# One decoder layer on one core: an expert stage that fetches its rows by number, and discarded products ahead of four waits of the attention stage

## The chip, the core and the metric

The kernel runs as one program on one core of a Trainium2 chip. Times are device microseconds (us) of that core; of several runs the median is quoted. The profile is one execution of the program under the hardware profiler. Its engines are PE (matrix products; PEld is its weight loads), DVE (vector), ACT (activation functions), POOL (general), and SP, which only issues transfers. A product here reads weights that were loaded into PE beforehand and a moving operand whose columns stream through; results go to banks of PSUM, from which DVE and ACT read. PE's granted clock has two levels, 1.2 and 2.4 GHz; the profile gives it as a share of the higher one.

## The reference, cut to what matters

Batch of 8, 256 tokens each, width 256, 16 heads, fp32 throughout. Three blocks, each with a residual and a layer norm:

```python
x = _layernorm(x + _L0_attn_ref(x, ...))                   # a gate: statistics of q and k, a small conv, softmax over tokens, then v and a projection
x = _layernorm(x + _L0_xattn_ref(ctx_1024, ctx_1024, x))   # attention over ctx, its own two norms and a small MLP
x = _layernorm(x + _L0_ffn_ref(x, ...))                    # self attention and, as its MLP, experts:

attn_out = _mha(x, in_proj_w, in_proj_b, out_proj_w, out_proj_b)
x = _layernorm(x + attn_out, ln1_g, ln1_b)
gp = softmax(xt @ w_group + b_group); g_idx = argmax(gp); g_prob = max(gp)          # one of 4 groups
ep_sel = softmax(xt @ w_expert[g_idx] + b_expert[g_idx])                            # one of 2 experts in it
flat_e = g_idx * 2 + argmax(ep_sel); gate = g_prob * max(ep_sel)
h = relu(xt @ w1[flat_e] + b1[flat_e])             # 256 -> 512
y = h @ w2[flat_e] + b2[flat_e]                    # 512 -> 256
x = _layernorm(x + gate * y, ln2_g, ln2_b)
```

So each of the 2048 tokens needs one of 8 experts, and the outermost norm of the layer needs the token's own row (x4 below, the input of the third block) beside the row that the experts read (x5).

## The kernel before, in words

Three functions stand one after the other, with a barrier of all engines (`next_stage`) between them.

**`gate_stage`** computes the first block's gate for all 8 batch elements. Its PE transposes the tiles `g_x` of x with products against `ident`, and DVE and ACT work through the statistics. POOL fills a tile `blank` with zeros (in the last column the number 2048) and writes it over the whole DRAM buffer `xs_d`, 23 tiles of 128 rows of 514 numbers. SP also loads what the next stage needs, `chunk` among it.

**`attention_stage`** runs both attention blocks. The batch goes in 4 pairs, with two lanes l (0 and 1) of a pair interleaved; `attention(i, l, a, beside)` is one of 16 calls: layer a (0 the cross attention, 1 the self attention), lane l, pair i. A call has 8 rounds of scores in one orientation (`wide<-a_K,a_Q`, line 974, four products each), of which DVE takes the maxima (line 1342), then 8 rounds in the other orientation (`wide<-a_Q,a_K`), of which ACT takes the exponential (line 1192), and the products with the values (line 963). What else the layer needs (projections, norms, the MLP, the residuals) is hung beside the rounds of another lane's call: tables of numbers (`AT_PE`, `AT_DVE`, `AT_ACT`, `AT_POOL`, `AT_SP`) tell, for each engine, which step n of the pieces `first`, `middle`, `last`, `own` and `tail` stands beside which round, and `walk` writes them out in that order. Each engine executes its list in order. Four waits of PE's list matter here:

- at the head of a call, for `k_r` and `q_r`: a transfer has laid the keys and queries of the call into `a_K` and `a_Q`;
- `middle` n == 0 and `last` n == 0, for `cx_ok`: DVE has divided the context by its sums (`a_ao`, line 1377), whose transposes (`turn`, line 921, products against `ident`) come next;
- `middle` n == 6, for `ln1`: DVE has ended the norm of the attention's output (`a_x`, line 1330), whose transposes (line 921 again) come next.

A call whose rounds carry a `middle` is a middle call: there are eight, four for each lane. The other eight carry `first`, `last`, `own` or `tail`. Biases of the projections enter as a product of four rows, `a_bsplit` times `a_chunk_r`, both written by DVE at the start of the stage.

**`moe_stage`** sorts the tokens by expert. DVE computes for each token, out of one-hot rows `m_oh` and two products of PE, its place (`m_slot`) in a list in which each expert's part is filled up to a multiple of 128: 23 tiles (`TILES`), one expert each. Rows of 514 numbers (x5, x4, gate, token number) are gathered in `m_xr`, 16 tiles of them by 16 transfers of SP, and POOL scatters each into `xs_d` with an indirect transfer (line 1563). SP waits for all 16 (`xs_w`) and reads the 23 tiles back, six ahead. Then, for tile c:

- PE transposes the tile (`m_xs`, line 1604), adds the bias of the first product as a product of 16 rows, `m_sel` times `m_bs` (line 1610), multiplies by w1 (line 133, bank `pH`), transposes the result (`m_hb`, line 1629), adds the second bias likewise (line 1619) and multiplies by w2 (line 133, bank `pY`). The rows of w1 and w2 are picked by a register which `expert` loads from `texp_i` (line 1520).
- ACT moves the transposes out of PSUM, and `m_hb` with the relu.
- DVE adds gate times y to x5 (`m_z`, line 1768), takes its norm (1773 to 1782), adds x4 (`m_u`, 1789) and takes the last norm's statistics (1794 to 1806).
- POOL computes the two reciprocal roots (lines 1570 and 1574) and scatters the finished rows to the output by token number (line 1580); ACT makes them with the last scale and shift.

## Time and profile before

| what | us |
|---|---|
| median of 3 runs (931.59, 934.66, 926.28) | 931.59 |
| the profiled execution's own time | 925.8 |
| its span | 923.9 |
| of it `gate_stage` | 0 to 86.2 |
| of it `attention_stage` | 86.2 to 740.4 |
| of it `moe_stage` | 740.4 to 923.9 |
| mean granted clock of PE | 0.847 |

The span is what the engines' records cover, and everything below is in microseconds from its start. In a row of the timeline the first number is the start, the second the duration, "128x512 ... x8" the shape and how many such instructions follow each other, and brackets give the idle time of the engine before it and what ended that. The stage borders are read from the barriers in the timeline.

### The profile page before, as it was taken

Reading aid. Unit: us, or ns where it says so; the run is one execution under the profiler, and the core shown is the slowest. Engines: PE = TensorE matmul, PEld = TensorE weight load, DVE = VectorE, ACT = ScalarE, POOL = GpSimd, SP = SyncE. Lnnn points to the kernel's source line nnn. Section 1 sums busy time; section 2 is a strip of 40 time slices with the busy share of each in tenths; the row PEclk is TensorE's granted clock in tenths of the full one; section 3 lists DMA queues with packets and bytes.
Section 4 is the critical chain, followed back from the end, with each engine's and each line's share of the span. In section 5 each row is a group of like instructions: output and inputs, shape, how many; then the busy total and the mean of one; then the engine's idle time right before and its main releaser. Section 6 shows DMA issues by size and latency. Waiting matters only on the chain. (4 is left out here: it accounts for less than half of the span.)

```text
span 923.9 us, 11767 instructions
## 1 busy us (share of the span) xinstructions
PE 695.4 (75%) x4012; PEld 443.1 (48%) x4012; DVE 470.2 (51%) x1248; ACT 261.7 (28%) x397; POOL 182.5 (20%) x211
## 2 busy tenths in 40 slices
PE   3961577979888797887887978879786700999993
PEld 3750444555555454555545555545453400565652
DVE  1884354555646456475474655745555270144443
ACT  1110122404244140433422314324042200234342
POOL 1001602102021010202112202011010015034445
PEclk9995778879898797989979799988796755899997
DMA  9590623052321214422305043210422088212210
GB/s 268 165 297 26 223 61 69 2 115 37 73 54 48 69 30 88 77 53 41 81 30 115 2 80 77 53 35 3 80 45 50 12 275 305 55 58 76 74 56 14
DMA packets 66014, 77.87 MB, mean 84 GB/s; under 512 B 10758, under 2 KB 53459, under 8 KB 65832
## 3 DMA queue, kind: packets, MB, share of 16 engines
q1 hardware_dynamic: 51576, 54.17, 23.5%
q10 hardware_dynamic: 10512, 10.62, 5.3%
q0 software_dynamic: 3872, 12.37, 4.2%
q8 instruction: 32, 0.52, 0.3%
q14 instruction: 22, 0.18, 0.1%
HBM read 32.76 MB, written 19.57 MB: 57 GB/s over the span
## 5 line engine op out<-in xcount | busy, mean ns | idle before, releaser
L1342 DVE TENSOR_REDUCE a_nmax<-wide 128x4 f32<-128x1024 f32 x128 | 151.5, 1216 | 75.0 <-PE wide L974 74.4
L1192 ACT ACTIVATE a_E<-wide 128x1024 f32<-128x1024 f32 x128 | 123.4, 1016 | 24.5 <-PE wide L974 24.1
L856 POOL TENSOR_TENSOR a_rstd<-a_var,nhalf 128x2 f32<-128x2 f32 x40 | 27.9, 698 | 513.9 <-DVE a_var L1307 513.9
L133 PE MATMUL bank<-a_th,dw 128*128 128x256 f32 x320 | 107.4, 482 | 10.1 <-DVE a_x L1317 6.6
L974 PE MATMUL wide<-a_K,a_Q 48*128 48x256 f32 x512 | 76.5, 400 | 32.7 <-DMA a_Q<-a_stage 21.5
L1165 ACT ACTIVATE a_th<-bank 128x512 f32<-128x512 f32 x48 | 28.7, 597 | 207.7 <-PE bank L921 207.7
L133 PE MATMUL bank<-dw,a_th 128*128 128x256 f32 x320 | 87.1, 406 | 0.0
L133 PEld LDWEIGHTS bank<-a_th,dw 128*128 128x128 f32 x320 | 69.3, 233 | 35.7 <-issue 15.2
L974 PEld LDWEIGHTS wide<-a_K,a_Q 48*128 48x128 f32 x512 | 49.8, 247 | 73.9 <-issue 46.4
L974 PE MATMUL wide<-a_Q,a_K 50*128 50x256 f32 x512 | 62.9, 337 | 19.6 <-ACT a_E L1192 10.8
L133 PEld LDWEIGHTS bank<-dw,a_th 128*128 128x128 f32 x320 | 62.4, 205 | 27.4 <-ACT a_th L1165 10.1
L963 PE MATMUL bank<-a_E,a_va 128*32 128x256 f32 x1024 | 73.5, 408 | 0.0
L974 PEld LDWEIGHTS wide<-a_Q,a_K 50*128 50x128 f32 x512 | 39.3, 196 | 52.1 <-ACT a_E L1192 24.5
L1293 DVE TENSOR_TENSOR a_stage<-bank,a_stage 128x256 fp32r<-128x256 f32 x64 | 24.0, 416 | 76.6 <-ACT a_stage L1173 76.6
L1768 DVE SCALAR_TENSOR_TENSOR m_z<-wide,m_xs 128x256 f32<-128x256 f32 x23 | 11.1, 484 | 95.1 <-PE wide L133 95.1
L1364 DVE COPY a_cu<-bank 128x256 f32<-128x256 f32 x64 | 26.9, 421 | 42.4 <-PE bank L963 42.4
L133 PE MATMUL bank<-w,m_xT 128*128 x92 | 47.4, 639 | 0.0
L133 PE MATMUL wide<-m_w,m_hT 128*128 x184 | 45.9, 392 | 0.9 <-ACT m_hT L1657 0.9
L1203 ACT ACTIVATE a_mrow<-bank 8x256 fp32r<-8x256 f32 x32 | 11.9, 373 | 115.7 <-PE bank L1025 114.3
L963 PEld LDWEIGHTS bank<-a_E,a_va 128*32 128x32 f32 x1024 | 27.8, 113 | 25.3 <-issue 8.8
L1300 DVE BATCH_NORM_STATS2 a_bn<-bank 128x6 f32<-128x256 f32 x48 | 18.3, 423 | 36.8 <-PE bank L133 36.0
L133 PEld LDWEIGHTS wide<-m_w,m_hT 128*128 128x128 f32 x184 | 33.1, 189 | 7.5 <-issue 1.3
(256 smaller groups left out, 977.8 us busy)
## 6 DMA issues: line engine op xcount, KB each, us to landing
a_K<-a_stage SPq DMA_DIRECT2D x64, 128.0 KB, 3.5
a_Q<-a_stage SPq DMA_DIRECT2D x64, 128.0 KB, 5.3
xs_d<-g_blank POOLq DMA_DIRECT2D x1, 5911.0 KB, 28.5
m_xs<-xs_d SPq DMA_DIRECT2D x23, 257.0 KB, 2.7
w<-in_w_dram SPq DMA_DIRECT2D x1, 4096.0 KB
a_K<-a_stage ACTq DMA_DIRECT2D x32, 128.0 KB, 3.0
a_Q<-a_stage ACTq DMA_DIRECT2D x32, 128.0 KB, 4.8
x_d<-a_x SPq DMA_DIRECT2D x16, 256.0 KB, 4.8
```

The costliest lines, as they stand in the source:

```text
L133: last = pe.matmul(out, left[c], right[c], start=(start and c == 0), stop=(stop and c == n - 1))
L856: pool.tensor_tensor(rstd[l][:, :], var[l][:, :], nhalf[:, 0:T], ALU.pow).then_inc(rs_ok[l].s, 1)
L963: last = pe.matmul(bank[32 * h:32 * h + 32, 0:S], va[l][:, kt, HC * (h // 2) + 2 * g + h % 2, :], Ex[g % 2][:, kt, h, :], start=(kt == 0), ...
L974: last = pe.matmul(pW[r % 2][:, c * 512 + e * S:c * 512 + (e + 1) * S], left[l][part_, s, tok(t)], right[l][part_, s, :], start=True, stop ...
L1165: act.activation(halves(dst[l]), pT[l][:, :], ACT.Copy).then_inc(done[l].s, 1)
L1192: act.activation(Ex[g % 2][:, kt, :, :], pW[r % 2][:, :].rearrange("p (h s) -> p h s", h=4), ACT.Exp, scale=HD ** -0.5).then_inc(ex.s, 1)
L1203: act.activation(mrow[:, h, 0, :], pT[l][0:HC, h * S:(h + 1) * S], ACT.Copy).then_inc(mx_hi[l].s, 1)
L1293: last = dve.tensor_tensor(stage[l][:, x_, c, 1, :], bank[l][:, c * S:(c + 1) * S], stage[l][:, x_, c, 0, :].bitcast(F32), SU)
L1300: last = dve.bn_stats(bn[l][:, t, :], y(t))
L1342: dve.tensor_reduce(nmax[l][:, t, :].rearrange("p (h c q e) -> p h q c e", h=HALVES, c=C, q=2)[:, jj // 2, jj % 2, :, :], pW[r % 2][:, :]. ...
L1364: dve.tensor_copy(cu[:, g, :], (pT, pD)[g % 2][l][:, 0:S]).then_inc(cu_ok[l].s, 1)
L1768: dve.scalar_tensor_tensor(z[c % 2][:, :], pY[c % 2][:, 0:D], xs[c % XB][:, GATE:GATE + 1], xs[c % XB][:, 0:D], MM, AD).then_inc(z_ok, 1)
```

## The change

Two things are changed together.

**The expert stage.** `xs_d`, its blank rows and the 16 scatters go. `attention_stage` now stores x5 and x4 side by side into `xc_d`, one row of 512 numbers for each token, by token number. In `moe_stage` DVE writes, for each of the 16 groups of 128 tokens, a matrix `place` (which row of its tile a token goes to) and `want` (which tile, times token number, times gate, and the tile alone); 16 fp32 products of PE, `place` against the 69 columns of `want`, sum up into token numbers `ids`, gates and output numbers `oids` of all 23 tiles. POOL then fetches the rows of a tile with one indirect transfer (`gather`): nine ahead at first (`AHEAD` is 8), then one for each tile. The 16-row bias products go. Instead b1 and b2 lie on all 128 partitions (2 MB and 1 MB, read by SP), DVE adds them (`inner` and `first_a`), picking the expert's part by a register that DVE itself loads, and the relu moves to the eviction of the transposes on ACT. DVE's order within a tile is another. PE waits for w2 (`w_in`) only ahead of the first product with it.

**The attention stage.** `warm(bank, n)` issues n products of `ident` with a part of `dw` whose result is never read. One such stands ahead of the wait for `k_r` and `q_r` in each of the 16 calls (behind a wait for `ex`, by which the bank that it writes is free), two ahead of each wait for `cx_ok` (`middle` and `last`, 16 places), and four (lane 0) or two (lane 1) ahead of the wait for `ln1`. The copy that makes `chunk_r` moves from the start of this stage to the end of `gate_stage`.

```diff
@@ gate_stage
-            pool.memset(blank[:, 0:2 * D + 1], 0.0).then_inc(zero_ok, 1)
-            pool.memset(blank[:, 2 * D + 1:ROW].bitcast(I32), B * S).then_inc(zero_ok, 1)
-            pool.wait_ge(zero_ok, 2)
-            pool.dma_start(xs_d.rearrange("(p n) d -> p n d", p=P),
-                           blank[:, :].unsqueeze(1).to_broadcast([P, TILES, ROW])).then_inc(zero_out, 16)
...
+            dve.wait_ge(chunk_in, 16)
+            dve.tensor_copy(ahead["chunk_r"][:, :], chunk[:, :])
@@ attention_stage
+            sp.dma_start(b2[:, :, :], I["b2"].partition_broadcast(P)).then_inc(w1_in, 16)
...
+            def warm(bank, n):
+                for _ in range(n):
+                    pe.matmul(bank[:, 0:S], ident[:, :], dw[:, W_K, 0, :], start=True, stop=True)
...
                 beside(0)
+                pe.wait_ge(ex.s, ex.at(i, max(number(l, a) - 2, -1)))
+                warm(pW[0], 1)
                 for c in range(C):
                     pe.wait_ge(k_r[c][l].s, k_r[c][l].at(i, a))
                     pe.wait_ge(q_r[c][l].s, q_r[c][l].at(i, a))
...
                 if n == 0:
+                    warm(pW[0], 2)
                     pe.wait_ge(cx_ok[l].s, cx_ok[l].at(i, 0))
                     turn(l, ao, tr_ao)
...
                 elif n == 6:
+                    warm(pT[l], (4, 2)[l])
                     pe.wait_ge(ln1[l].s, ln1[l].at(i, 0))
                     turn(l, x2, tr_x2)
...
@@ moe_stage, SP
             sp.dma_start(cst[:, :], I["cst"].partition_broadcast(P)).then_inc(cst_in, 16)
+            sp.dma_start(b1[:, :, :], I["b1"].partition_broadcast(P)).then_inc(b_in, 16)
             sp.dma_start(w2[:, :, :, :], I["w2"].rearrange("e (c p) f -> p e c f", p=P)).then_inc(w_in, 16)
@@ moe_stage, POOL
-            for n in range(NT):
-                pool.indirect_dma_start(out=xs_d, out_offset=bass.IndirectOffsetOnAxis(ap=slot[:, n:n + 1], axis=0),
-                                        in_=xr[:, n, :], in_offset=None).then_inc(xs_w, 16)
+            def gather(c):
+                done(pool, u_ok, c - XB)
+                pool.indirect_dma_start(out=xs[c % XB][:, :], out_offset=None, in_=xc_d,
+                                        in_offset=bass.IndirectOffsetOnAxis(ap=ids[:, c:c + 1], axis=0)
+                                        ).then_inc(xs_in[c % XB], 16)
+
+            pool.wait_ge(id_ok, 1)
+            for c in range(AHEAD):
+                gather(c)
             for c in range(TILES + 4):
+                if there(c + AHEAD):
+                    gather(c + AHEAD)
@@ moe_stage, PE
+            for n in range(NT):
+                if n % 4 == 0:
+                    pe.wait_ge(place_ok, n // 4 + 1)
+                last = pe.matmul(bank[0][:, 0:3 * TILES], place[:, n, :], want[:, n, :, :].rearrange("p k c -> p (k c)"),
+                                 start=(n == 0), stop=(n == NT - 1))
...
-                    pe.matmul(pH[l][:, :], sel[:, c + 1, :], bs[:, 0:F], start=True, stop=False)
...
-                    pe.matmul(pY[l][:, 0:D], sel[:, c - 1, :], bs[:, F:], start=True, stop=False)
@@ moe_stage, ACT
-                    act.activation(hb[l][:, :], pH[l][:, :], ACT.Relu).then_inc(hb_ok, 1)
...
-                    act.activation(halves(hT[l]), pHT[l][:, :], ACT.Copy).then_inc(hT_ok, 1)
+                    act.activation(halves(hT[l]), pHT[l][:, :], ACT.Relu).then_inc(hT_ok, 1)
@@ moe_stage, DVE
+            for n in range(0, NT, 4):
+                dve.tensor_tensor(place[:, n:n + 4, :], line[:, :].unsqueeze(1).to_broadcast([P, 4, P]),
+                                  r16[4][:, n:n + 4].unsqueeze(2).to_broadcast([P, 4, P]), ALU.is_equal).then_inc(place_ok, 1)
...
+            def inner(c):
+                e = expert(dve, c)
+                done(dve, h_mm, c)
+                done(dve, h_tr, c - 2)
+                dve.tensor_tensor(hb[c % 2][:, :], pH[c % 2][:, :], b1[:, bass.ds(e, 1), :].rearrange("p o f -> p (o f)"), AD
+                                  ).then_inc(hb_ok, 1)
+
+            def first_a(c):
+                e = expert(dve, c)
+                done(dve, y_mm, c)
+                done(dve, z_ok, c - 2)
+                dve.tensor_tensor(y[c % 2][:, :], pY[c % 2][:, 0:D], b2[:, bass.ds(e, 1), :].rearrange("p o f -> p (o f)"), AD
+                                  ).then_inc(y_ok, 1)
```

How the lists of the engines change is seen at three places. First PE, in the list of `attention_stage`, from the transposes of the sums of one call (`a_cu`) over `middle` 0 to 3 into the next call's first score rounds. Before (line 921 is `turn`, `a_ao` and `a_x` its two uses):

```order
L1038 MATMUL bank<-ident,a_cu 128x128 x8
L921 MATMUL bank<-ident,a_ao 128x128 x4
L927 MATMUL bank<-a_q,ident 128x512
L133 MATMUL bank<-dw,a_th 128x256 x4
L974 MATMUL wide<-a_K,a_Q 128x256 x4
L921 MATMUL bank<-ident,a_x 128x128 x4
L974 MATMUL wide<-a_K,a_Q 128x256 x12
```

Now the same stretch, in a call of lane 1 (line 920 is `warm`):

```order
L1037 MATMUL bank<-ident,a_cu 128x128 x8
L920 MATMUL wide<-dw,ident 128x256 x2
L914 MATMUL bank<-ident,a_ao 128x128 x4
L924 MATMUL bank<-a_q,ident 128x512
L132 MATMUL bank<-dw,a_th 128x256 x4
L920 MATMUL wide<-dw,ident 128x256
L971 MATMUL wide<-a_K,a_Q 128x256 x4
L920 MATMUL bank<-dw,ident 128x256 x2
L914 MATMUL bank<-ident,a_x 128x128 x4
L971 MATMUL wide<-a_K,a_Q 128x256 x12
```

Three groups of products have come in, each just ahead of an instruction that waits, and nothing else has moved.

The second place is DVE in the steady tiles of `moe_stage`. Before, one tile:

```order
L1768 SCALAR_TENSOR_TENSOR m_z<-wide,m_xs 128x256
L1789 SCALAR_TENSOR_TENSOR m_u<-m_z,m_rstd,m_xs 128x256
L1773 BN_STATS m_bn<-m_z 128x6
L1794 BN_STATS m_bn<-m_u 128x6
L1777 BN_AGGR m_mv<-m_bn 128x2
L1798 BN_AGGR m_mv<-m_bn 128x2
L1806 SCALAR_TENSOR_TENSOR m_mr<-m_mv,m_rstd 128x1
L1781 TENSOR_SCALAR m_var<-m_mv 128x1
L1782 SCALAR_TENSOR_TENSOR m_z<-m_z,m_mv,m_gain 128x256
L1802 TENSOR_SCALAR m_var<-m_mv 128x1
```

Now the first two thirds of a tile (lines 1785 to 1794, the norm of `m_z`, follow); 1767 is `inner` and 1774 `first_a`:

```order
L1521 TENSOR_LOAD m_texp_i
L1521 ISA x2
L1767 ISA
L1767 TENSOR_TENSOR m_hb<-bank,m_b 128x512
L1801 SCALAR_TENSOR_TENSOR m_u<-m_z,m_rstd,m_xs 128x256
L1806 BN_STATS m_bn<-m_u 128x6
L1818 SCALAR_TENSOR_TENSOR m_mr<-m_mv,m_rstd 128x1
L1521 TENSOR_LOAD m_texp_i
L1521 ISA x2
L1774 ISA
L1774 TENSOR_TENSOR m_y<-wide,b 128x256
L1810 BN_AGGR m_mv<-m_bn 128x2
```

Two register loads and two operations stand new in each tile; the second half of the norm of tile c - 2 now lies among the work on tile c - 1.

The third is POOL, from the start of `moe_stage` into its loop. Before:

```order
L1554 AFFINE_SELECT m_low<-m_low 128x128
L1557 TENSOR_TENSOR m_bl<-m_bias,m_bs 8x768
L1563 DMA xs_d<-m_xr,m_slot 2944x514 x16
L1570 TENSOR_TENSOR m_rstd<-m_var,nhalf 128x1 x2
L1574 TENSOR_TENSOR m_rstd<-m_var,nhalf 128x1
```

Now:

```order
L1539 AFFINE_SELECT m_low<-m_low 128x128
L1544 DMA m_xs<-xc_d,m_ids 128x512 x9
L1558 TENSOR_TENSOR m_rstd<-m_var,nhalf 128x1
L1544 DMA m_xs<-xc_d,m_ids 128x512
L1558 TENSOR_TENSOR m_rstd<-m_var,nhalf 128x1
L1562 TENSOR_TENSOR m_rstd<-m_var,nhalf 128x1
L1544 DMA m_xs<-xc_d,m_ids 128x512
```

Sixteen scatters have become nine gathers ahead of the loop, and one more gather stands ahead of the roots of each tile up to tile 14.

## Rows read from the trace of the kernel before

**Rows 1.** Timeline of PE (first row) and DVE (second), `gate_stage` and after it.

```profile
23.14 0.66 PE L315 MATMUL wide<-ident,g_x 128*128 128x128 f32 x4 [4.52 <-DMA g_x<-in_x_dram]
...
91.18 0.92 DVE L1281 CAST a_chunk_r<-chunk 4x512 fp32r<-4x512 f32 x1 [4.95 <-issue]
```

**Rows 2.** DMA issues: tiles, queue, count, KB each, median us to landing.

```profile
xs_d<-g_blank POOLq DMA_DIRECT2D x1, 5911.0 KB, 28.5
...
m_w<-in_w_dram SPq DMA_DIRECT2D x1, 4096.0 KB, 24.5
```

**Rows 3.** Windows of `attention_stage`: length, busy us by engine, granted clock, DMA share, GB/s.

```profile
129.00:698.00 569.00, 469.97 (x3053) 294.53 (x3053) 309.98 (x694) 184.13 (x256) 88.45 (x87) 0.88 0.28 58
...
269.50:273.20 3.70, 3.70 (x10) 2.08 (x8) 0.00 (x0) 0.60 (x1) 0.00 (x0) 0.54 0.47 66
...
317.00:327.40 10.40, 9.69 (x38) 5.91 (x37) 6.97 (x8) 1.22 (x3) 0.27 (x1) 0.52 0.01 2
...
399.00:406.00 7.00, 6.93 (x25) 4.38 (x25) 5.88 (x10) 0.97 (x2) 0.00 (x0) 0.52 0.14 38
...
505.00:518.80 13.80, 11.95 (x45) 7.39 (x46) 9.60 (x11) 1.57 (x3) 1.27 (x1) 0.51 0.01 2
```

**Rows 4.** PE's waits by line: us in total, times, longest.

```profile
PE wide L974 <- DMA a_Q<-a_stage: 21.5, 11, 7.2
PE bank L921 <- DVE a_ao L1377: 20.0, 16, 1.3
```

**Rows 5.** Timeline of PE, middle calls of lane 0 and lane 1.

```profile
310.45 1.98 PE L133 MATMUL bank<-dw,a_th 128*128 128x256 f32 x8
...
315.96 0.66 PE L921 MATMUL bank<-ident,a_x 128*128 128x128 f32 x4 [2.50 <-DVE a_x L1330]
...
356.18 0.66 PE L921 MATMUL bank<-ident,a_x 128*128 128x128 f32 x4 [1.55 <-DVE a_x L1330]
```

**Rows 6.** Timeline of DVE, the maxima of the middle call of lane 0.

```profile
315.82 4.76 DVE L1342 TENSOR_REDUCE a_nmax<-wide 128x4 f32<-128x1024 f32 x4
...
326.63 2.36 DVE L1342 TENSOR_REDUCE a_nmax<-wide 128x4 f32<-128x1024 f32 x2 [1.30 <-PE wide L974]
```

**Rows 7.** The chain that ended last, ahead of the first tile: start, us, step.

```profile
779.20 3.07 DMA xs_d<-m_xr,m_slot
782.29 2.72 DMA m_xs<-xs_d
785.14 0.66 PE bank L1604 x2
```

**Rows 8.** Timeline of PE and DVE, start of `moe_stage`.

```profile
751.91 0.63 PE L1592 MATMUL wide<-m_oh,m_ones 128*128 128x128 f32 x2
...
758.70 0.29 DVE L1747 TENSOR_REDUCE m_r<-m_rank 128x16 f32<-128x128 f32 x1
759.11 0.34 DVE L1750 TENSOR_TENSOR m_cmp_t<-m_cst,m_ntile 128x184 f32<-128x184 f32 x1
```

**Rows 9.** Window of one steady tile, columns as in rows 3.

```profile
836.41:841.63 5.22, 5.22 (x21) 3.19 (x20) 2.32 (x11) 2.06 (x5) 2.28 (x3) 1.00 0.27 76
```

**Rows 10.** Timeline of PE, the two bias products of that tile.

```profile
836.41 0.49 PE L1610 MATMUL bank<-m_bs,m_sel 16*128 16x512 f32 x1
...
838.75 0.38 PE L1619 MATMUL wide<-m_bs,m_sel 16*128 16x256 f32 x1
```

**Rows 11.** Line 1520, PE's register loads: ns min/median/max, first and last start.

```profile
L1520 PEldq TENSOR_LOAD <-m_texp_i x46: 295/301/492, 785.8 to 905.2; - x46
L1520 PEldq FUSED_REGOPS  x46: 151/151/171, 786.4 to 905.6; - x46
L1520 PEldq SEQ_ASSERT  x46: 18/18/28, 786.6 to 905.8; - x46
```

**Rows 12.** Groups by line: busy us, mean ns of one, idle before, releasers.

```profile
L1563 POOL DMA_INDIRECT xs_d<-m_xr,m_slot x16 | 15.5, 969 | 18.7 <-DVE m_slot L1748 14.2 <-issue 4.6
...
L1293 DVE TENSOR_TENSOR a_stage<-bank,a_stage 128x256 fp32r<-128x256 f32 x64 | 24.0, 416 | 76.6 <-ACT a_stage L1173 76.6
...
L1425 DVE TENSOR_TENSOR a_va<-bank,rows 128x512 f32<-128x512 f32 x8 | 5.5, 692 | 2.7 <-PE bank L133 2.7
```

More of the change, by code:

```diff
@@ L39 @@
 TILES = NT + E - 1
-ROW = 2 * D + 2
+ROW = 2 * D
 QUADS = H // 4
@@ L181, in gate_stage @@
         prod = sb("prod", [P, T, D])
-        blank = sb("blank", [P, ROW])
         c12 = sb("c12", [P, 2])
@@ L627, in both @@
             return [sb(f"{name}{l}", shape, dt) for l in range(2)]
-        cin, x, pos, rows, brow, bfeat, chunk, part, wr = (
-            ahead[n] for n in "cin x pos rows brow bfeat chunk part wr".split())
-        chunk_r = sb("chunk_r", [2 * C, C * S], F32R)
+        cin, x, pos, rows, brow, bfeat, chunk_r, part, wr = (
+            ahead[n] for n in "cin x pos rows brow bfeat chunk_r part wr".split())
         bsplit = sb("bsplit", [2 * C, 3, P], F32R)
@@ L1280, in _ @@
             flat_s = bsplit[:, :, :].rearrange("p n f -> p (n f)")
-            step(dve.tensor_copy(chunk_r[:, :], chunk[:, :]))
             step(dve.tensor_copy(flat_s, flat_b))
@@ L1442, in _, with moe_stage @@
             walk(dve, AT_DVE, attention, own, tail, first, middle, last)
-XB, UB = 6, 4
-GATE, TOKEN = 2 * D, 2 * D + 1
-def moe_stage(nc, I, sem, ident, nhalf, logit, w1, bank, x4_d, x5_d, xs_d, out):
+XB, UB = 11, 4
+AHEAD = 8
+def moe_stage(nc, I, sem, ident, nhalf, logit, w1, b2, bank, xc_d, out):
     with ExitStack() as ctx:
@@ L1458, in moe_stage @@
         w2 = sb("w2", [P, E, FC, D])
-        bias = sb("bias", [E, F + D])
-        bs, bl = sb("bs", [2 * E, F + D], F32R), sb("bl", [E, F + D], F32R)
-        which = some(3, "which", [2 * E, 1])
-        at16 = sb("at16", [2 * E, 2 * E])
-        sel = sb("sel", [2 * E, TILES, P], F32R)
-        xr = sb("xr", [P, NT, ROW])
+        b1 = sb("b1", [P, E, F])
+        past = sb("past", [P, NT, TILES + 1])
+        want = sb("want", [P, NT, 3, TILES])
+        place = sb("place", [P, NT, P])
+        line = sb("line", [P, P])
+        gate = sb("gate", [P, NT])
+        gates = sb("gates", [P, TILES])
+        free = sb("free", [P, TILES])
         gain = sb("gain", [P, D])
@@ L1505, in moe_stage @@
             one(n) for n in "x_tr h_mm h_tr y_mm xT_ok hb_ok hT_ok o_ok rs1_ok rs2_ok".split())
-        z_ok, s1_ok, a1_ok, c_ok, var1_ok, u_ok, s2_ok, a2_ok, var2_ok, mr_ok = (
-            one(n) for n in "z_ok s1_ok a1_ok c_ok var1_ok u_ok s2_ok a2_ok var2_ok mr_ok".split())
+        y_ok, z_ok, s1_ok, a1_ok, c_ok, var1_ok, u_ok, s2_ok, a2_ok, var2_ok, mr_ok = (
+            one(n) for n in "y_ok z_ok s1_ok a1_ok c_ok var1_ok u_ok s2_ok a2_ok var2_ok mr_ok".split())
         pX, pH, pHT, pY = bank[0:2], bank[2:4], bank[4:6], bank[6:8]
@@ L1588, in _ @@
             pe.wait_ge(masks, 1)
+            pe.matmul(bank[5][:, 0:P], ones[:, :], low[:, :], start=True, stop=True).then_inc(line_mm, 1)
             pe.wait_ge(oh_ok, 1)
@@ L1634, in _ @@
             act.dma_start(gain[:, :], I["rows"][R_FG2].partition_broadcast(P)).then_inc(c_in, 16)
-            act.wait_ge(b_in, 32)
-            act.activation(bs[0:E, :], bias[:, :], ACT.Copy).then_inc(b_hi, 1)
             act.wait_ge(g_in, 1)
@@ L1807, in shift @@
                                          ).then_inc(mr_ok, 1)
-            for c in range(TILES + 2):
-                now, old, older = there(c), there(c - 1), there(c - 2)
-                if now:
-                    first_b(c)
-                if old:
-                    second_a(c - 1)
-                if now:
-                    first_c(c)
-                if old:
-                    second_b(c - 1)
-                if now:
-                    first_d(c)
-                if old:
-                    second_c(c - 1)
-                if older:
-                    shift(c - 2)
-                if now:
-                    first_e(c)
-                if old:
-                    second_d(c - 1)
+            for c in range(-1, TILES + 3):
+                if there(c + 1):
+                    inner(c + 1)
+                if there(c - 2):
+                    second_a(c - 2)
+                    second_b(c - 2)
+                if there(c - 3):
+                    shift(c - 3)
+                if there(c - 1):
+                    first_a(c - 1)
+                if there(c - 2):
+                    second_c(c - 2)
+                if there(c - 1):
+                    first_b(c - 1)
+                if there(c - 2):
+                    second_d(c - 2)
+                if there(c - 1):
+                    first_c(c - 1)
+                    first_d(c - 1)
+                    first_e(c - 1)
 def layouts(inputs):
```

142 lines of the change are left out of this document (62 added, 80 removed).

## The prediction

> **What bounds the kernel now.** I read the windows of the three stages first, then PE's waits and timeline inside them, and last the chain of work that ended last ahead of the first expert tile. The attention stage is the largest, and in its main part PE is busy for 469.97 of 569 us at a mean granted clock of 0.88 [rows 3]. That mean is made of two levels: stretches at 2.4 GHz, and some fifteen at 1.2 GHz, of which four stand in the rows (0.54, 0.52, 0.52, 0.51). A mean of 0.88 needs 2 x 0.12 = 24% of the time at half level, some 137 us. What PE did before each is to be seen in its waits: 16 waits of 1.25 us for the divided context, and in each middle call one for the norm, 2.50 us in lane 0 and 1.55 us in lane 1 [rows 4, 5]; the stretch from 317 begins behind such a wait. In the expert stage two things count: the long way to the first tile, which ends with a scatter of 3.07 us, a reload of 2.72 us and the first transposes at 785.14 [rows 7], and then a tile every 5.22 us, with PE busy for all of it at full clock and DVE for 2.32, ACT for 2.06, POOL for 2.28 [rows 9]. PE is the bound there and every other engine has more than half a tile free.
>
> **Gate stage.** The blank rows were 5.9 MB in a transfer of 28.5 us [rows 2], issued beside the loads of x, and PE waits 4.52 us for a tile of x at 23.14 [rows 1]. Without them that wait goes, and the return of the clock with it: 4 to 6.5 us, I take 5. Behind it DVE bounds the stage, and the moved copy (0.92 us, in a place where DVE had idled 4.95 us [rows 1]) now lies on its chain. Net 4.
>
> **Attention stage, what the discarded products cost.** One has 256 columns of fp32; eight records, which are four such products, take 1.98 us [rows 5], so 0.5 us at full level and 1.0 at half. Two fit into the wait of 1.25 us, four into 2.50, two into 1.55; at half level two (2.0) don't fit into 1.25 and would push by 0.75, which bounds the harm at 16 x 0.75 = 12 us if the clock stays down. The single product at the head of a call has a wait to hide in in 11 of 16 calls [rows 4]; in the other five it costs up to 5 x 0.5 = 2.5 us, and nothing where the maxima of the rounds are behind anyway. I take 1.1.
>
> **What they give.** In a middle call at half level DVE starves for scores: its eight maxima run from 315.82 to 326.63 + 2.36 = 328.99, with gaps [rows 6]. One takes 4.76 / 4 = 1.19; eight of them and one small operation of about 0.4 between them end at 325.7 if PE keeps up. That is 3.3 us for 10.4 us at half level, 0.31 for each. Lane 0: four middle calls, 4 x 3.3 = 13.2. Lane 1's longest stretches are 13.8 us [rows 3]; between 10.4 and 13.8 I take 12.6 x 0.31 = 3.9, four of them, 15.6. Behind the divided context of the other calls there are four short stretches like that at 269.50, where PE is busy throughout: 3.70 x (1 - 0.54) = 1.7 at most, with the waits behind them 1.5, so 6.0. Three like that at 399.00 (7 us) lie in calls in which DVE has other work too: a third of 7 x 0.31 = 2.2, so about 0.8 each, 2.4. Together 37.2 - 1.1 = 36. I don't count every stretch as gone, since the clock may have fallen by a wait that gets no product ahead of it (the transfer of keys is awaited up to 7.2 us [rows 4]): eight tenths, **29**. Bounds: 12, where only the short stretches and half of lane 0's go, and 38.
>
> **Expert stage, up to the first tile.** DVE's last common step ends at 758.70 + 0.29 = 759.0 [rows 8]. Added then: two small operations at 0.2 and five over 16 x 23 = 368 columns. The rows beside it are 0.34 for 184 columns and 0.69 for 512 [rows 8, 12]; at 0.56 that is 3.2, to 762.2, and the first quarter of `place` (512 columns, 0.69) to 762.9. The 16 products: one of 128 columns takes 0.63 with the clock down [rows 8]; 69 columns cost between 69/128 of that (0.34) and all of it, I take 0.5, so 8.0 us (5.4 to 10). Then a copy of 0.3, to 771.2, and the first gather by the row of the scatter, 3.07 [rows 7]: the first transposes at 774.3, or 771.7 by the lower price and 776.3 by the higher. I take 773.3, since the lower rows of `place` allow it only where PE's clock comes up, and gain 785.14 - 773.3 = 11.8. In the first tile both bias products fall away (0.49 + 0.38 = 0.87 [rows 10]) and `inner` adds about 0.1 more than the relu took: **12.6** in all. w2 (4 MB in 24.5 us before [rows 2]) now follows 2 MB of b1 and, by that rate, needs 37 us from the stage's start at 741, to 778; the first product with it comes some 6 us behind the first transposes, at 779. That holds by a hair.
>
> **Expert stage, a steady tile.** PE: 5.22 - 0.87 = 4.35 [rows 9, 10], between 4.1 and 4.5 as their switches go too or not. DVE: 2.32 now, plus `first_a` at 0.42 and `inner` at 0.69, both by rows of the same shape out of PSUM [rows 12], 3.43; plus two register loads. One is 0.301 + 0.151 + 0.018 = 0.47, and 0.8 from its start to the end of its assertion [rows 11]: 785.8 to 786.6. All hidden under earlier work they cost 0, bare 2 x 0.47 = 0.94, with every gap 1.6: 3.43 to 5.07, I take 4.37. PE has the same loads, and there they hide fully; on DVE a wait follows each, so I take the middle. POOL: 2.28 plus a gather at the spacing of the scatters, 0.97 + 4.6 / 15 = 1.27 [rows 12], 3.6. ACT: the same pieces, 2.06. So PE and DVE stand nearly even at **4.4** (4.1 to 5.1), and 20 tiles of 0.82 are 16.4. The last tiles run on the chain through POOL and ACT and lose about 0.4 by DVE's new order. 16.0.
>
> The Trainium skill, DMA: Bandwidth & Descriptors, Latency and other measured facts, states a floor of some 600 ns for a tensor_load. The row disagrees: 301 ns in the median of 46 [rows 11], and the row decides. By the page, as an estimate, DVE would stand at 5.0 and the gain of the tiles at 5.
>
> **The sum** against the profiled execution (925.8, of which 923.9 span): 4 + 29 + 12.6 + 16.0 = 61.6, hence 864. The profiled execution was the fastest of the four known, 5.8 below the median of the three; I expect a median some 4 above its like, **868**.
>
> **Rivals.** *A, the clock isn't held.* The products run (they stand in PE's list), but the stretches at half level come all the same, since the wait still leaves 0.25 to 0.75 us idle beside them. For it: PE was busy for all 3.70 us from 269.50 and still at 0.54, so busy time alone doesn't bring the clock back at once [rows 3]. Against it: a tile without gaps runs at 1.00 [rows 9]. Then only 4 + 28.6 remain, 893, with the median's 4 about 897.
>
> *B, the expert tile stays at about 5.1.* Two register loads stand bare in DVE's list, each ahead of an operation for which PE or the other half of a tile waits, and DVE takes PE's place as the bound. Gain of the tiles 2 instead of 16: 868 + 14 = 882.
>
> *C, the gathers hold POOL up, and the kernel is slower.* The gather stands ahead of both roots in POOL's list; DVE's `m_u` and the output wait for these. The other gains are 46 us; a tile would have to take 5.22 + 46 / 23 = 7.2 for nothing to be left, so a gather 7.2 - 2.28 = 4.9. At 6 us it is 23 x 1.1 = 25 us slower, 957. Nearest row: 1.27, four times less [rows 12]. The Trainium skill, SBUF — State Buffer, SBUF: two separate sides, says that certain operations of DVE lock GpSimd out of a shared port, so that it can't write the descriptors of its transfers (3100 ns for a transfer of 620). By that rule, with DVE busy for almost all of a tile, C would be the case. No slowing shows in the scatters, which kept 1.27 from first to last, but DVE did little beside most of them.
>
> *D, more than forecast.* All stretches go, and the tile comes down to PE's 4.1: 868 - 8 - 6, about 853.
>
> **How the numbers follow.** Forecast 0.65, A 0.13, B 0.14, D 0.05, C 0.03. The range takes in the forecast with the bounds of its terms (attention 12 to 38, tiles 2 to 22), D and B, and of A only a case in which some stretches go: 848 to 895. Some 1% is what a measurement of this kernel can tell from no change, 922 to 941 here. Everything but C lies below 922, and so does C while a gather is under 4 us: faster 0.95, same 0.03, slower 0.02.
>
> **What the profile of the changed kernel would show.** Right: no transfer of 28.5 us at the start and the wait at 23 gone; granted clock over 0.95 in the middle calls, the eight maxima back to back, middle calls about 37 to 38 us apart; first transposes of the expert stage about 45 us earlier than 785 and some 33 us behind the stage's start instead of 44.7; tiles of 4.4 with DVE and PE both nearly full. Wrong: windows of middle calls still near 0.5 (A), DVE idle behind register loads (B), gathers over 2 us apart (C), or a wait for w2 ahead of the first product with it, which would give back what the fetch wins.

## The result, and the profile after

The changed kernel takes 862.33 us in the median of 4 runs (856.78 to 872.22) against 931.97 for the kernel before; the ratio is 0.924 with a 95% interval of 0.9168 to 0.9312. Ratios leave out every run more than 1.5% longer than the fastest of its kernel, such as that of 872.22, and the profiled executions of three experiments (without the context's products, one more in the fourth round, three at the head) are such longer ones. Forecast were 868 and a range of 848 to 895. The profiled execution took 860.68 with a span of 858.9, which is 65.0 less than before. By stage, from the starts of the first score products and of the expert stage in the two timelines:

| stretch | before | after | less | forecast |
|---|---|---|---|---|
| start to the first score products of call 0 | 120.0 | 114.2 | 5.9 | 4 |
| from there to the expert stage | 620.4 | 589.5 | 30.8 | 29 |
| expert stage to the first `m_z` | 59.0 | 43.9 | 15.1 | 12.6 |
| first to last `m_z` (23 tiles) | 110.5 | 97.2 | 13.3 | 16.0 |
| last `m_z` to the end | 14.0 | 14.1 | -0.1 | |

Windows of the kernel after answer to [rows 3] and [rows 9]; their columns are those of [rows 3]. The first is the main part of the attention stage, by the same work as the 569 us of [rows 3], the second the whole stretch of the second line of the table, the next three are the middle calls 5 (lane 0), 6 (lane 1) and 13 (lane 0), then the way to the first tile and one steady tile:

```profile
123.10:663.10 540.00, 469.48 (x3191) 299.01 (x3191) 309.51 (x694) 184.15 (x256) 88.46 (x87) 0.95 0.30 61
...
114.16:703.70 589.54, 506.13 (x3406) 322.19 (x3406) 333.47 (x739) 196.30 (x273) 89.90 (x90) 0.93 0.28 57
...
292.84:330.96 38.12, 32.63 (x222) 20.91 (x222) 23.26 (x56) 11.87 (x16) 5.87 (x6) 1.00 0.34 65
330.96:370.18 39.22, 35.24 (x214) 21.74 (x215) 21.39 (x47) 11.86 (x16) 8.32 (x8) 0.87 0.28 61
...
586.87:623.51 36.64, 32.58 (x222) 20.88 (x222) 22.27 (x52) 11.86 (x16) 5.87 (x6) 1.00 0.27 52
...
703.65:733.60 29.95, 9.05 (x38) 8.33 (x38) 19.42 (x75) 0.56 (x2) 3.57 (x6) 0.50 0.65 226
...
773.60:778.02 4.42, 4.42 (x20) 3.08 (x19) 3.71 (x13) 1.47 (x3) 3.38 (x5) 1.00 0.28 89
```

Middle calls at a granted clock of 1.00 stand beside others that still lose it (0.87). PE's busy time in the stage hardly changed (508.73 before in the same stretch at 0.86, 506.13 now with 142 more records): the products put on about what the clock took off, and the stage is shorter by time in which PE stood idle, 111.7 us before and 83.4 now.

PE's waits answer to [rows 4], us in total, times, longest:

```profile
PE wide L971 <- DMA a_Q<-a_stage: 15.7, 11, 6.8
...
PE bank L914 <- DVE a_ao L1378: 6.2, 16, 0.4
```

The 16 waits of 1.25 us have become 16 of 0.39: two products fill the rest. Timeline of PE, then of DVE, in call 13 answer to [rows 5] and [rows 6]:

```profile
586.34 0.59 PE L920 MATMUL wide<-dw,ident 128*128 128x256 f32 x2
586.87 0.50 PE L971 MATMUL wide<-a_K,a_Q 48*128 48x256 f32 x4
587.30 1.99 PE L920 MATMUL bank<-dw,ident 128*128 128x256 f32 x8
589.68 0.66 PE L914 MATMUL bank<-ident,a_x 128*128 128x128 f32 x4 [0.39 <-DVE a_x L1331]
...
592.09 0.50 PE L971 MATMUL wide<-a_K,a_Q 48*128 48x256 f32 x4 [0.78 <-DVE a_nmax L1343]
```

```profile
589.54 4.76 DVE L1343 TENSOR_REDUCE a_nmax<-wide 128x4 f32<-128x1024 f32 x4
594.55 1.23 DVE L1343 TENSOR_REDUCE a_nmax<-wide 128x4 f32<-128x1024 f32 x1 [0.25 <-PE wide L971]
595.69 0.40 DVE L1359 TENSOR_TENSOR a_mrow<-bank,a_mrow 8x256 fp32r<-8x256 f32 x1
596.03 3.46 DVE L1343 TENSOR_REDUCE a_nmax<-wide 128x4 f32<-128x1024 f32 x3
```

One product is two records and takes 0.5 us, as forecast; of the 2.50 us ahead of the norm's transposes 0.39 stay empty, and the eight maxima run nearly without a gap, 9.95 us instead of the 13.17 of [rows 6].

Timeline of the way to the first tile, where [rows 7] and [rows 8] stood:

```profile
718.21 0.29 DVE L1734 TENSOR_REDUCE m_r<-m_rank 128x16 f32<-128x128 f32 x1
...
722.41 7.07 PE L1586 MATMUL bank<-m_want,m_place 128*128 128x69 f32 x32 [10.44 <-DVE m_place L1747]
...
730.07 1.19 POOL L1544 DMA_INDIRECT m_xs<-xc_d,m_ids  x1 [25.70 <-DVE m_ids L1756]
...
733.65 0.66 PE L1598 MATMUL bank<-ident,m_xs 128*128 128x128 f32 x2 [4.18 <-DMA m_xs<-xc_d,m_ids]
```

The last step that both kernels share now ends 14.8 us behind the start of the stage, where it ended 18.6 behind it before; the rest is 15.2 to the first transposes, forecast 14.3.

In the steady tile DVE's register loads (line 1521 by engine; ns min/median/max) and the gaps that they leave ahead of `inner` and `first_a` (timeline of DVE):

```profile
L1521 DVEq TENSOR_LOAD <-m_texp_i x46: 300/303/558, 730.2 to 843.5; - x46
L1521 DVEq FUSED_REGOPS  x46: 190/190/203, 730.8 to 843.8; - x46
L1521 DVEq SEQ_ASSERT  x46: 23/23/39, 731.0 to 844.0; - x46
```

```profile
776.08 0.69 DVE L1767 TENSOR_TENSOR m_hb<-bank,m_b 128x512 f32<-128x512 f32 x1 [0.28 <-issue]
...
778.01 0.42 DVE L1774 TENSOR_TENSOR m_y<-wide,b 128x256 f32<-128x256 f32 x1 [0.33 <-issue]
...
829.90 0.69 DVE L1767 TENSOR_TENSOR m_hb<-bank,m_b 128x512 f32<-128x512 f32 x1 [0.28 <-PE wide L1623]
```

DVE is busy for 3.71 of 4.42 us and stands in the two gaps of this tile for another 0.61, in which nothing that the profile shows is waited for; in other tiles the gap of 0.28 is put down to a wait for PE (last row). PE, whose products' ends the profile models, is shown busy for all of 4.42 as well. So the window alone doesn't tell which of the two sets the tile; the run with one register load does.

### The profile page after: what moved, and what is told of

Its sections match the earlier page's. It is cut to its first block and busy times, and to the rows that moved or that the text cites. A ratio compares the mean times of both kernels' runs of the same rounds, so it can differ in the third digit from the quotient of the medians.

```text
span 858.9 us, 12272 instructions
## 1 busy us (share of the span) xinstructions
PE 677.9 (79%) x4144; PEld 446.9 (52%) x4144; DVE 500.9 (58%) x1304; ACT 247.0 (29%) x373; POOL 187.8 (22%) x214
## 5 line engine op out<-in xcount | busy, mean ns | idle before, releaser
L132 PE MATMUL bank<-a_th,dw 128*128 128x256 f32 x320 | 99.5, 454 | 11.5 <-DVE a_x L1318 8.1
L971 PE MATMUL wide<-a_K,a_Q 48*128 48x256 f32 x512 | 68.8, 359 | 28.3 <-DMA a_Q<-a_stage 15.7
L132 PE MATMUL bank<-dw,a_th 128*128 128x256 f32 x320 | 84.3, 396 | 0.0
L132 PEld LDWEIGHTS bank<-a_th,dw 128*128 128x128 f32 x320 | 64.9, 218 | 34.2 <-issue 15.9
L971 PEld LDWEIGHTS wide<-a_K,a_Q 48*128 48x128 f32 x512 | 43.3, 212 | 65.7 <-issue 36.1
L132 PEld LDWEIGHTS bank<-dw,a_th 128*128 128x128 f32 x320 | 59.6, 198 | 24.2 <-ACT a_th L1167 10.5
L960 PE MATMUL bank<-a_E,a_va 128*32 128x256 f32 x1024 | 70.7, 395 | 0.9 <-ACT a_E L1194 0.9
L971 PEld LDWEIGHTS wide<-a_Q,a_K 50*128 50x128 f32 x512 | 38.7, 192 | 52.6 <-ACT a_E L1194 24.5
L132 PEld LDWEIGHTS wide<-m_w,m_hT 128*128 128x128 f32 x184 | 35.1, 192 | 17.1 <-issue 13.4
L1175 ACT ACTIVATE a_stage<-bank 128x512 fp32r<-128x512 f32 x32 | 19.1, 598 | 61.2 <-PE bank L132 53.9
```

The lines of the kernel that those rows point to most:

```text
L132: last = pe.matmul(out, left[c], right[c], start=(start and c == 0), stop=(stop and c == n - 1))
L960: last = pe.matmul(bank[32 * h:32 * h + 32, 0:S], va[l][:, kt, HC * (h // 2) + 2 * g + h % 2, :], Ex[g % 2][:, kt, h, :], start=(kt == 0), ...
L971: last = pe.matmul(pW[r % 2][:, c * 512 + e * S:c * 512 + (e + 1) * S], left[l][part_, s, tok(t)], right[l][part_, s, :], start=True, stop ...
L1175: act.activation(stage[l][:, x_, :, 0, :], bank[l][:, :].rearrange("p (c s) -> p c s", c=C), ACT.Copy).then_inc(done[l].s, 1)
```

## Experiments

Each changes the kernel after, unless it says before; times are medians, ratios (with their 95% intervals) stand against the kernel before on the same chip. What a single stage does is read from the one profiled execution of each run; in the attention stage that calls for caution, since the stretches at half level aren't the same in every execution.

**Without the discarded products.**

```diff
-                for _ in range(n):
+                for _ in range(0):
```

> The changed kernel with the count of discarded products set to 0 in all four places; all else stays. Theory (the products hold the clock): the stretches at half level return, from the first score products of call 0 to the start of the expert stage it takes 620 us again instead of 589, and the time is 893, within 5. Rival (the 31 us of the attention stage came from other edits, the stores of x4 and x5 or the moved copy): the stage stays near 590 and the time near 862.

Measured: 896.5 us, ratio 0.9631 (0.9593 to 0.9669). From the first score products to the expert stage, as a window of this run:

```profile
114.29:741.96 627.67, 513.49 (x3264) 321.88 (x3264) 333.48 (x739) 196.35 (x273) 89.75 (x90) 0.85 0.26 54
```

627.7 us instead of 589.5, at 0.85 instead of 0.93, while every other stretch stays within 0.3 us of the kernel after. The products carry the whole gain of this stage; the stores of x4 and x5 by token and the moved copy give none of it. The stage takes 7.3 us more here than in the kernel before, which the whole time doesn't bear out as a cost: 932.0 less what the other stretches gained (5.9, 15.1 and 13.3, less 0.1) is 897.8, and 896.5 was measured.

**Short products: the same 72 in the same places, with 32 columns.**

```diff
-                    pe.matmul(bank[:, 0:S], ident[:, :], dw[:, W_K, 0, :], start=True, stop=True)
+                    pe.matmul(bank[:, 0:32], ident[:, :], dw[:, W_K, 0, 0:32], start=True, stop=True)
```

> The changed kernel with the same 72 discarded products in the same places, each of 32 columns instead of 256, so that it fills about an eighth of the time. Theory (what holds the level is how much of the wait PE works): as good as without any, 890 to 897. Rival (it is enough that PE does something in each wait): as with the full ones, 860 to 866.

Measured: 892.8 us, ratio 0.960 (0.9549 to 0.965); the same window is 620.77 us long at 0.86:

```profile
114.03:734.80 620.77, 523.38 (x3406) 338.46 (x3406) 334.20 (x738) 196.20 (x273) 89.81 (x90) 0.86 0.27 54
```

As good as none. PE's waits for the divided context:

```profile
PE bank L914 <- DVE a_ao L1378: 14.2, 16, 0.9
```

The short products leave 0.89 of 1.25 us empty, the full ones 0.39; so they fill more than the eighth that I expected, and still give next to nothing. It isn't enough that PE does something in each wait: of these two lengths only the one that fills most of it gives the gain.

**One group left out at a time.** Without the products at the norm (`middle` n == 6), without those at the divided context (n == 0 of `middle` and `last`), and without the one at the head of each call:

```diff
-                    warm(pT[l], (4, 2)[l])
```

> The changed kernel without the discarded products ahead of the wait for the norm in middle calls (24 of the 72); the other 48 stay. Theory (each group bridges its own wait, and the long stretches at half level begin behind this one): the eight middle calls go back to 40 to 42 us each, the attention stage takes some 20 us more, time 882. Rival (some products anywhere are enough to keep the level): the stage stays within 5 us, 862 to 867.

```diff
-                    warm(pW[0], 2)
...
-                    warm(pW[0], 2)
```

> The changed kernel without the two products ahead of each of the 16 waits for the divided context; the other 40 stay. Theory (each group bridges its own wait, and this one opened only short stretches): four stretches of 3.7 us at half level come back, at 1.5 each 6 us, and two or three middle calls lose the level since two waits now lie close together: 870. Rival (the two waits in a row are what brings the level down, so the products at the norm alone don't hold it): as much as without any of them, 890.

```diff
-                warm(pW[0], 1)
```

> The changed kernel without the one product at the head of each of the 16 calls. Theory (one product of 0.5 us against waits of 0.5 to 2.5 us does little, and costs what it takes where nothing is waited for): 859 to 863, no difference. Rival (it closes the gap between the other two groups): 6 to 10 us slower.

Measured: 887.5 us (0.9573; 0.9499 to 0.9648), 871.4 (0.9344; 0.9267 to 0.9422) and 883.5 (0.9531; 0.9458 to 0.9604). The granted clock of the eight middle calls, from one window for each call:

| kernel | lane 0: calls 1, 5, 9, 13 | lane 1: calls 2, 6, 10, 14 |
|---|---|---|
| before | 0.88 0.88 0.88 0.88 | 0.83 0.87 0.83 0.83 |
| after | 0.92 1.00 0.96 1.00 | 1.00 0.87 0.91 0.91 |
| without all | 0.84 0.87 0.84 0.83 | 0.83 0.88 0.84 0.84 |
| without the norm's | 0.87 0.88 0.87 0.87 | 0.87 0.87 0.87 0.87 |
| without the context's | 1.00 0.92 1.00 1.00 | 0.87 0.87 0.87 0.87 |
| without the head's | 1.00 0.92 1.00 1.00 | 0.87 0.87 0.87 0.87 |

Two of the windows without the head's product, calls 9 and 10:

```profile
450.40:487.89 37.49, 32.20 (x219) 20.53 (x220) 23.10 (x55) 11.85 (x16) 5.87 (x6) 1.00 0.35 67
487.89:528.30 40.41, 34.68 (x212) 21.40 (x213) 21.53 (x48) 11.85 (x16) 8.34 (x8) 0.87 0.32 61
```

At the norm the expectation held. At the context it held for the time, but the interval overlaps with that of the kernel after (0.9168 to 0.9312), so the 9 us aren't clear of no difference, and that row of the table is a hint at most. At the head it fell: I had it as no difference, and 16 products of 0.5 us are worth some 20 us. The three waits follow each other within 7 us (in call 13 the instructions behind them start at 583.2, 586.9 and 589.7). In lane 1, where only two products stand at the norm and the transfer of queries keeps PE waiting as well, all four calls stand at 0.87 in each of the three runs; in lane 0, with four at the norm, most calls keep the level without either of the other two groups. The effects don't add up: by the medians the three removals cost 25, 9 and 21 us, together 55, and all of them at once 34 (by the ratios 31, 10 and 27, and 36).

**Four products at the norm in lane 1 too.**

```diff
-                    warm(pT[l], (4, 2)[l])
+                    warm(pT[l], (4, 4)[l])
```

> The changed kernel with four products instead of two ahead of the norm's wait in lane 1 as well (80 in all). Theory (what is left at half level in lane 1, in calls 6, 10 and 14, begins since 0.5 to 1.25 us of that wait stay empty): those calls come down from 38 to 39 us to 36, the stage by 6 us, 856. Rival (these stretches begin at the wait of 0.8 us for a maximum, a round later): no stretch goes and the products that find no wait cost 4 x 0.5 us, 864.

Measured: 865.9 us, 0.9249 (0.9176 to 0.9323), no difference. In the profiled execution calls 6 and 10 hold the level (1.00, 35.6 and 36.8 us), calls 2 and 14 don't (0.87). In lane 0, where this run changes nothing, calls 1, 5 and 13 stand lower than in the kernel after (0.91, 0.88 and 0.87). The window of call 13, and rows of PE's timeline in it and ahead of it:

```profile
584.64:625.18 40.54, 36.94 (x222) 23.28 (x222) 22.51 (x53) 11.87 (x16) 5.88 (x6) 0.87 0.24 47
```

```profile
580.95 0.66 PE L914 MATMUL bank<-ident,a_ao 128*128 128x128 f32 x4 [0.38 <-DVE a_ao L1378]
...
587.46 0.66 PE L914 MATMUL bank<-ident,a_x 128*128 128x128 f32 x4 [0.39 <-DVE a_x L1331]
...
589.88 0.80 PE L971 MATMUL wide<-a_K,a_Q 48*128 48x256 f32 x4 [0.78 <-DVE a_nmax L1343]
```

These are the waits of call 13 in the kernel after (0.39, 0.39 and 0.78), which ran at 1.00, and here the four records behind the last of them take 0.80 us instead of 0.50. So the waits that are left don't settle whether a single call keeps the level, and what else does stays open. The run is inconclusive for the four products, and a single entry of the table above proves little; what all calls of a row show together, and the whole times, carry the argument.

**One register load for a tile.**

```diff
+            held = {}
             def inner(c):
-                e = expert(dve, c)
+                e = held[c] = expert(dve, c)
...
             def first_a(c):
-                e = expert(dve, c)
+                e = held.pop(c)
```

> The changed kernel with the expert's number loaded once for a tile on the vector engine: the register that inner has loaded is kept for first_a two steps later. Theory (the vector engine bounds a tile, and its register loads lie partly bare): a tile falls from 4.42 to what PE needs, 4.1, and the time by 20 x 0.3 = 6 us to 856. Rival (PE or the round trip over the statistics sets 4.42): tiles stay at 4.42 and the time at 862.

Measured: tiles of 4.10 in place of 4.42, from first to last `m_z` 89.1 us instead of 97.2. A window of one tile, and two rows of DVE's timeline:

```profile
780.00:784.10 4.10, 4.10 (x20) 2.89 (x19) 3.71 (x13) 1.02 (x3) 3.50 (x5) 1.00 0.31 94
```

```profile
779.72 0.69 DVE L1769 TENSOR_TENSOR m_hb<-bank,m_b 128x512 f32<-128x512 f32 x1 [0.28 <-PE bank L132]
...
781.33 0.42 DVE L1776 TENSOR_TENSOR m_y<-wide,b 128x256 f32<-128x256 f32 x1
```

The gap of 0.33 ahead of `first_a` is gone, the one of 0.28 ahead of `inner`, which still loads the register, is put down to PE, and PE is shown busy for all of 4.10, as it was for all of 4.42. Only DVE's list was changed, so DVE set the 4.42, by a load that lay bare ahead of `first_a`. The whole time shows none of the 8 us (856 was expected): 861.9, 0.9234 (0.9179 to 0.9289); in the profiled execution the attention stage took 598.6 instead of 589.5, with more stretches at half level. Nothing of this edit lies there.

**The blank rows written again**, 5.9 MB from the gate stage to a buffer that nothing reads:

```diff
+            pool.memset(blank[:, :], 0.0).then_inc(zero_ok, 1)
+            pool.wait_ge(zero_ok, 1)
+            pool.dma_start(xs_d.rearrange("(p n) d -> p n d", p=P),
+                           blank[:, :].unsqueeze(1).to_broadcast([P, TILES, 2 * D + 2])).then_inc(zero_out, 16)
...
+            pool.wait_ge(zero_out, 16)
```

> The changed kernel with the 5.9 MB of blank rows written again from the gate stage, into a buffer that nothing reads. Theory (the blank rows delay the loads of x): the wait of 4.5 us near 23 returns and call 0 starts 6 us later, time 868. Rival (the 6 us come from the moved copy and the operations at the border of the stages): start of call 0 within 1 us of the changed kernel, 862.

Measured: the first score products of call 0 stand at 120.45 instead of 114.16, and the wait is back (timeline of PE):

```profile
22.10 1.11 PE L315 MATMUL wide<-ident,g_x 128*128 128x128 f32 x4 [3.29 <-DMA g_x<-in_x_dram]
```

The whole time, 875.6 (0.9439; 0.9385 to 0.9492), rose by more than these 6.3 us; the profiled execution, 6.8 longer than that of the kernel after, doesn't show where the rest comes from, and it stays open.

**The kernel before, with ACT's exponentials ahead of its copy of the biases.**

```diff
-            act.wait_ge(b_in, 32)
-            act.activation(bs[0:E, :], bias[:, :], ACT.Copy).then_inc(b_hi, 1)
...
             act.activation(ee[:, :, :, :], el[:, :, :, :], ACT.Exp).then_inc(e_ex, 1)
+            act.wait_ge(b_in, 32)
+            act.activation(bs[0:E, :], bias[:, :], ACT.Copy).then_inc(b_hi, 1)
```

> The kernel before, with one thing changed: on ACT the copy of the biases, which waits for their transfer, stands behind the two exponentials instead of ahead of them. Theory (3 to 4 us of the shorter way to the first tile, which the prediction didn't have, come from the exponentials waiting behind that copy): the first transposes come 3.5 us sooner after the start of the stage, 41.3 instead of 44.8, time 928 on a day when the kernel before takes 932. Rival (the scatters wait for the loads of their rows anyway): 44.8 stays, 932.

Measured: 933.7 us, 1.0021 (0.9986 to 1.0056). The wait that this edit takes away, in ACT's timeline of the kernel before (first two rows), and the first exponential in that of the kernel after (3.6 and 0.6 us behind the start of the stage):

```profile
743.20 0.84 ACT L1636 ACTIVATE m_bs<-m_bias 8x768 fp32r<-8x768 f32 x1 [6.37 <-DMA m_bias<-in_b_dram]
743.95 0.24 ACT L1638 ACTIVATE m_gx<-m_gl 128x64 f32<-128x64 f32 x1
```

```profile
704.21 0.26 ACT L1630 ACTIVATE m_gx<-m_gl 128x64 f32<-128x64 f32 x1 [4.33 <-DVE m_gl L1663]
```

In this run DVE's shared chain ends 16.3 us behind the start of the stage instead of 18.6, by 2.3 of the 3.8 us that the change made it shorter. The other 1.5 stand in the same trace beside POOL's product of the biases (line 1557), which the change takes out too:

```profile
747.35 1.79 POOL L1557 TENSOR_TENSOR m_bl<-m_bias,m_bs 8x768 fp32r<-8x768 f32 x1 [3.06 <-ACT m_bs L1640]
747.37 1.82 DVE L1695 TENSOR_TENSOR m_r<-m_r,m_ohg 128x16 f32<-128x16 f32 x1
```

The same operation of DVE takes 0.18 and 0.19 us in the steps before. In the kernel before, another step of the chain (line 1683) takes 1.24 us beside that product, and 0.23 in the kernel after. No run takes POOL's product out alone, so this part is read from the rows and not shown by an edit.

Of the 2.3 us little is lost to the loads of the rows, for which the first scatter now waits in the chain that ended last:

```profile
754.49 6.02 DMA m_xr<-x_d
...
761.34 1.07 POOL xs_d L1563
```

The first transposes still come 1.9 sooner; the first `m_z` doesn't come sooner at all (59.3 behind the start of the stage, 59.0 before). Behind the transposes PE stays at half level for longer: the products of the second tile, in this run and in the kernel before:

```profile
793.38 3.78 PE L133 MATMUL bank<-w,m_xT 128*128 x4
```

```profile
792.07 1.98 PE L133 MATMUL bank<-w,m_xT 128*128 x4
```

So the copy did hold the exponentials up, as the theory had it, the rows took 0.4 us of that, and in this kernel the clock took the rest.

**Further on the same way**: one register load, four products at the norm in both lanes, and two at the head; then one more ahead of the scores of the fourth round; or, instead of that, three at the head. The first two edits are those above; cut here to the third.

```diff
-                warm(pW[0], 1)
+                warm(pW[0], 2)
```

> The changed kernel with one load of the expert's number for a tile on the vector engine, four products ahead of the norm in both lanes, and two instead of one at the head of each call. Theory (the groups bridge one row of waits, and the weakest link decides; the head's wait in lane 1 still leaves 0.7 to 1.4 us empty): lane 1's middle calls all come down to 36, the attention stage to 575, the tiles to 4.1, time 846. Rival (a second product at the head mostly delays the first scores): 16 x 0.5 us more and nothing back, 860.

```diff
+                        if r == 3:
+                            warm(pT[l], 1)
                         pe.wait_ge(mx.s, mx.at(i, n - 2))
```

> As the run with two at the head, and one product more ahead of the wait of 0.8 us for a maximum in the fourth round of each call. Theory (what is left begins behind this wait): 3 to 6 us less than the run with two at the head. Rival (that wait is too short to matter, and where the level holds the product delays the scores that the maxima need): up to 16 x 0.5 = 8 us more.

```diff
-                warm(pW[0], 1)
+                warm(pW[0], 3)
```

> As the run with two at the head, with three. Theory (two already bridge it): 16 x 0.25 to 0.5 us, 4 to 8 us slower than with two. Rival (waits of up to 1.4 us behind the one product need three): 3 to 6 us faster than with two.

Measured: 850.7 us (0.9163; 0.9114 to 0.9212), 845.6 (0.9054; 0.9002 to 0.9105) and 845.5 (0.9079; 0.9035 to 0.9123). With two at the head the profile has tiles of 4.10 and all middle calls of lane 0 at 1.00, of lane 1 at 0.91, 0.91, 0.91 and 1.00, so the theory held only in part (a stage of 575 and lane 1 without loss were expected); the stage:

```profile
115.20:697.83 582.63, 502.69 (x3452) 324.39 (x3452) 333.11 (x739) 196.01 (x273) 89.85 (x90) 0.95 0.29 58
```

By its interval the run with two isn't clear of the kernel after. The last two lie clearly below it (their intervals end below 0.9168, where its begins). The product in the fourth round gives 5 us by the medians and 10 by the ratios, clear of the run with two, where the theory expected 3 to 6; three at the head give 5 and 8, as the rival there had it, though the intervals overlap a little. The costs that the expectations counted, up to 8 us of products that find no wait, don't show; the profiles of these two aren't read here.

## Why the prediction was right, and where it wasn't

**The gate stage** came out at 5.9 instead of 4: the wait for x went as said, writing the blank rows again brought the 6.3 back, and the moved copy cost 0.41 and not 0.92 (below).

**The attention stage** came out at 30.8 where 29 was forecast, by the mechanism named: the mean clock of the main part went from 0.88 to 0.95, so some 54 us at half level are left of 137 (2 x 0.05 x 540), and without the products all of it comes back. The sign that the prediction named, over 0.95 in the middle calls, holds for four of the eight. Two steps were wrong. The step "the single product at the head of a call ... costs up to 2.5 us, and nothing where the maxima are behind anyway. I take 1.1" counted this group as a cost alone; leaving it out costs 21 us. And the stretches were taken as independent, each tied to one wait, where the runs show that the waits of a call hang together: leaving out any one of three groups took all four middle calls of lane 1 to 0.87. The eight tenths, which were a guess at what would fail, hid that, and that the stage came out within 2 us is in part luck: lane 0's middle calls gave 12.3 of 13.2, lane 1's 9.4 of 15.6, all other calls 9.2 of 8.4. Rival A fell, though a part of it stands in what is left, of which the last three runs took some more.

**The way to the first tile** gained 15.1 instead of 12.6. The products took 7.07 (8.0 forecast), `place` came when it should (3.9 behind the shared chain), the first gather took 3.6 (3.07 by the scatter's row). In the first tile, from the transposes to `m_z`, the gain was 0.3 and not 0.8. What the sum lacked is the 3.8 us by which the chain ahead of all that became shorter: ACT's exponentials had stood behind a copy that waited for the biases (2.3 by the run above), and the change removed that copy from ACT's list, and from POOL's the product beside which DVE was held up (the rest, as far as the rows tell). I had read what the change adds to each list, and not what goes out ahead of a step on the critical way. The fear for w2 was wrong too: it lands 21.0 us after its issue at 704.5, some 19 ahead of the product that needs it; the 24.5 of [rows 2] had been beside the loads and scatters that are gone.

**The steady tile** is 4.42 against 4.4. Its parts were right as well: 0.69 and 0.42 for the two additions, a gather at 0.97 to 0.99 + 0.30, POOL at 3.38 of 3.6, and DVE as the bound with its loads partly hidden: 0.33 of 0.8 lay bare ahead of `first_a`, and whether the 0.28 ahead of `inner` is the load's isn't shown. PE's own need is 4.10, the lower end of what I gave it, so the tie that I forecast is a lead of DVE by 0.32, and B and D were both near: one load fewer is D's tile. From first to last `m_z` the gain is 13.3 and not 16, since two tiles took 4.78 and the last two 4.01 where they had taken 3.20: the drain, put at 0.4, is what was mis-sized. C fell: gathers take the 1.27 of the scatters (0.97 and 0.30 in the steady tiles), with DVE busy for 84% of the tile.

The total, 65.0 by the spans, against 61.6, is right by terms that err by 1.9, 1.8, 2.5 and -2.7.

## What to carry to other kernels

When a stage runs at half clock for stretches, look for the waits ahead of each and fill them with products that nobody reads. Short ones gave next to nothing here; those that left 0.39 of 1.25 and of 2.50 us gave the gain. Waits that lie close together may hang together, so test each group by leaving it out, and look at more than one call before you explain one. Where a change takes an instruction out of a queue, look at what stood behind it there, and beside it on other engines. A register load ahead of an operation can lie bare (0.33 us a tile here on DVE, none seen on PE before): where the number is the same, load once and keep it.

## What the runs showed of the hardware that I had not expected

A copy on DVE of 4 rows took anything from 0.41 to 1.92 us, and the long ones lie beside work of POOL. Timeline of DVE and POOL in the kernel after, around the border of the first two stages:

```profile
79.68 0.41 DVE L545 CAST chunk_r<-g_chunk 4x512 fp32r<-4x512 f32 x1
...
84.19 1.27 POOL L866 TENSOR_TENSOR x<-x,rows 128x512 f32<-128x512 f32 x1
84.82 0.84 DVE L1283 CAST a_bsplit<-bfeat 4x384 fp32r<-4x384 f32 x1 [4.72 <-issue]
85.51 3.85 POOL L837 MEMSET a_K<- 32x2048 f32 x2
```

and in the kernel before:

```profile
90.56 1.27 POOL L873 TENSOR_TENSOR x<-x,rows 128x512 f32<-128x512 f32 x1
...
91.89 3.92 POOL L844 MEMSET a_K<- 32x2048 f32 x2
92.14 1.92 DVE L1282 CAST a_bsplit<-bfeat 4x384 fp32r<-4x384 f32 x1
```

With POOL idle the larger of the copies (512 columns) takes 0.41. Begun while a POOL operation runs, a copy ends 0.2 to 0.3 us after that operation does: 85.66 after 85.46, 92.10 [rows 1] after 91.83, 94.06 after the first of the two fills, 93.85. The two operations of DVE that were held up beside the product of the biases end within 0.1 us of it. That POOL is the cause is read from these ends; no run moves a POOL operation alone. The Trainium skill, SBUF — State Buffer, SBUF: two separate sides, describes an exclusive lock of a port that the two engines share, held for a whole instruction; these rows agree. The other direction, DVE holding up POOL's gathers (rival C), didn't show in any of the 23.
